# Attention and routed feed-forward kernel: the projection, rotation and split chain of each group about three units earlier, the router's ranks at the group's end

### What is the reference?

```python
# x, ctx: (32, 128, 128) float32; 16 heads of 8; 8 experts, 2 per token
def xattn(q, k, v):                       # q = layernorm(x), k = v = ctx
    q = rotary(q @ Wq.T + bq, 1250)
    k = rotary(k @ Wk.T + bk, 1250)
    v = v @ Wv.T + bv
    scores = einsum('bhqd,bhkd->bhqk', qh, kh) * 8 ** -0.5 - causal * 1e7
    out = einsum('bhqk,bhkd->bhqd', softmax(scores), vh)
    return out @ Wo.T + bo
x = x + xattn(layernorm(x), ctx, ctx)

def ffn(x):
    h = mod(int32(x[:, :2].sum(1)), 8)
    sel = [h, mod(h + 1, 8)]
    y = 0
    for e in range(8):
        w = any(sel == e) / 2
        y += w[:, None] * (relu(x @ W1[e] + b1[e]) @ W2[e] + b2[e])
    return y
out = x + ffn(layernorm(x))
```

### What does the change do?

In every engine's program the work on group `g + 2` moves. The k projections go from units 6 and 8 to 5 and 7, the transposition of x from 10 to 8, the q projections from 12 and 14 to 10 and 12, with the rotations on VectorE beside them. The split of k goes from units 11 to 13 to units 8 to 11; that of q goes from units 0 to 2 of the next group to units 13 to 15. SyncE issues the write of q behind the read of k at the start of the next group, ahead of that batch's maxima rows, and reads q back in the same batch, where it had read it in the one after. The q split of group 1 and its write go ahead of the first step. The ranks of the router go from unit 0 of the group after to unit 14, the places from unit 0 to unit 15 (each one group earlier by number), and the bias sum `add_bo` now stands behind the class chain.

```diff
@@ sync @@
             k_write(1)
+            q_write(1)
             maxima_rows(0, 0)
...
                 if b == 0 and grp(1) is not None:
                     k_read(grp(1), 1 - own, n)
+                    if not (known(n) and n == 0):
+                        q_write(grp(1))
...
                     maxima_rows(n + 1, (k + 1) % CYCLE)
-                if b == 1 and grp(1) is not None:
+                if b == 0 and grp(1) is not None:
                     q_read(grp(1), 1 - own)
...
-                if b == 0 and grp(1) is not None:
-                    q_write(grp(1))
@@ gpsimd @@
             take_part1(1, 0)
+            take_part0(1, 1)
+            take_part1(1, 1)
...
-                    if b == 0:
-                        if u == 0 and grp(1) is not None:
-                            take_part0(grp(1), 1)
-                        if u == 2 and grp(1) is not None:
-                            take_part1(grp(1), 1)
-                        if u == 3 and grp(-2) is not None:
-                            scatter(grp(-2), own, 0)
-                    if b == 1:
-                        if u < 3 and grp(-2) is not None:
-                            scatter(grp(-2), own, u + 1)
-                    if b == 2:
-                        if u == 2 and grp(-1) is not None:
-                            rstd2(grp(-1))
-                        if u == 3 and grp(2) is not None:
-                            take_part0(grp(2), 0)
-                    if b == 3 and u == 1 and grp(2) is not None:
-                        take_part1(grp(2), 0)
+                    if at in (9, 13) and grp(2) is not None:
+                        take_part0(grp(2), at // 12)
+                    if at in (11, 15) and grp(2) is not None:
+                        take_part1(grp(2), at // 12)
+                    if 3 <= at < 7 and grp(-2) is not None:
+                        scatter(grp(-2), own, at - 3)
+                    if at == 10 and grp(-1) is not None:
+                        rstd2(grp(-1))
@@ scalar @@
+            part0(1, 1)
+            part1(1, 1)
...
-                    if b == 0 and grp(1) is not None:
-                        if u == 0:
-                            part0(grp(1), 1)
-                        if u == 1:
-                            part1(grp(1), 1)
-                    if b == 1 and u == 0 and grp(2) is not None:
+                    at = 4 * b + u
+                    if at == 3 and grp(2) is not None:
                         evac_ctxT(grp(2))
-                    if b == 1 and u == 3 and grp(2) is not None:
+                    if at == 6 and grp(2) is not None:
                         norm_x(grp(2), own)
-                    if b == 2 and u == 2 and grp(2) is not None:
+                    if at == 8 and grp(2) is not None:
                         part0(grp(2), 0)
                         evac_xT(grp(2))
-                    if b == 2 and u == 3 and grp(-1) is not None:
+                    if at == 10 and grp(2) is not None:
+                        part1(grp(2), 0)
+                    if at == 11 and grp(-1) is not None:
                         route_norm(grp(-1), 1 - own)
-                    if b == 3 and u == 0 and grp(2) is not None:
-                        part1(grp(2), 0)
+                    if at == 13 and grp(2) is not None:
+                        part0(grp(2), 1)
+                    if at == 15 and grp(2) is not None:
+                        part1(grp(2), 1)
@@ tensor @@
-                    if b == 0 and u == 0 and grp(-2) is not None:
-                        ranks(grp(-2), own)
-                    if b == 0 and u == 2 and grp(1) is not None:
+                    at = 4 * b + u
+                    if at == 2 and grp(1) is not None:
                         project_v(grp(1))
-                    if b == 1 and grp(2) is not None:
-                        if u == 0:
+                    if at == 14 and grp(-1) is not None:
+                        ranks(grp(-1), 1 - own)
+                    if grp(2) is not None:
+                        if at == 3:
                             ctx_transpose(grp(2), own)
-                        if u == 2:
-                            project(grp(2), 0)
-                    if b == 2 and grp(2) is not None:
-                        if u == 0:
-                            project(grp(2), 1)
-                        if u == 2:
+                        if at == 8:
                             x_transpose(grp(2), own)
-                    if b == 3 and u in (0, 2) and grp(2) is not None:
-                        project(grp(2), 2 + u // 2)
+                        if at in (5, 7, 10, 12):
+                            project(grp(2), (5, 7, 10, 12).index(at))
...
-            ranks(NG - 2, (NG - 2) % 2)
@@ vector @@
+                    at = 4 * b + u
+                    if at == 2 and grp(1) is not None:
+                        keep_v(grp(1), 1 - own)
+                    if at == 4 and grp(2) is not None:
+                        stats_x(grp(2), own)
+                    if at in (5, 7, 10, 12) and grp(2) is not None:
+                        i, half = divmod((5, 7, 10, 12).index(at), 2)
+                        rotate(grp(2), i, half)
+                        if half:
+                            add_halves(grp(2), i)
+                    if at == 9 and grp(-1) is not None:
+                        route_stats(grp(-1), 1 - own)
+                    if at == 13:
+                        if grp(-1) is not None:
+                            route_class(grp(-1), 1 - own)
+                        if grp(1) is not None:
                             add_bo(grp(1), 1 - own)
-                        if u == 1 and grp(-1) is not None:
-                            route_class(grp(-1), 1 - own)
+                    if at == 15 and grp(-1) is not None:
+                        route_place(grp(-1), 1 - own)
...
-            route_place(NG - 2, (NG - 2) % 2)
```

More of the change, by code:

```diff
@@ L511, in step @@
                 for u in range(UNITS):
-                    if b == 1 and u == 2 and grp(2) is not None:
+                    at = 4 * b + u
+                    if at == 4 and grp(2) is not None:
                         rstd(grp(2))
                     mask(n, k, u)
-                    if b == 0:
-                        if u == 0 and grp(1) is not None:
-                            take_part0(grp(1), 1)
-                        if u == 2 and grp(1) is not None:
-                            take_part1(grp(1), 1)
-                        if u == 3 and grp(-2) is not None:
-                            scatter(grp(-2), own, 0)
-                    if b == 1:
-                        if u < 3 and grp(-2) is not None:
-                            scatter(grp(-2), own, u + 1)
-                    if b == 2:
-                        if u == 2 and grp(-1) is not None:
-                            rstd2(grp(-1))
-                        if u == 3 and grp(2) is not None:
-                            take_part0(grp(2), 0)
-                    if b == 3 and u == 1 and grp(2) is not None:
-                        take_part1(grp(2), 0)
+                    if at in (9, 13) and grp(2) is not None:
[6 more added lines that the diff above has]
+                        rstd2(grp(-1))
             run_steps(pool, step)
```

### What did one profiled run look like?

How to read it: one execution, slowest core, us unless ns; L and a number is a source line. 1 busy time by engine, 2 the same in 40 slices (tenths; PEclk the granted TensorE clock), 3 DMA queues, 4 the chain that set the end, 5 groups by cost and what they waited for, 6 DMA issues and landing times.

```text
span 492.9 us, 11926 instructions
## 1 busy us (share of the span) xinstructions
PE 398.0 (81%) x3695; PEld 289.3 (59%) x3696; DVE 329.5 (67%) x939; ACT 217.7 (44%) x564; POOL 261.6 (53%) x431
## 2 busy tenths in 40 slices
PE   3548797998889888988886887205999999999993
PEld 1215355555455454554453543105999999999993
DVE  7637666797899698898883873372656656656651
ACT  3412543674666545745652645202334334334330
POOL 6532656577768469676674584430334444444332
PEclk9957989899999889998997997555999999999997
DMA  6295727335546256174386230152111211111100
GB/s 193 69 217 141 170 77 205 75 107 155 110 121 171 54 150 169 32 206 110 119 224 145 73 129 5 43 129 65 35 53 50 62 48 47 59 39 56 55 26 0
DMA packets 50963, 49.24 MB, mean 100 GB/s; under 512 B 7009, under 2 KB 45798, under 8 KB 50928
## 3 DMA queue, kind: packets, MB, share of 16 engines
q1 hardware_dynamic: 47568, 41.95, 32.5%
q0 software_dynamic: 2784, 6.32, 4.0%
q10 hardware_dynamic: 576, 0.53, 0.5%
HBM read 28.44 MB, written 20.53 MB: 99 GB/s over the span
## 4 chain that ended last, share of the span: by engine, by line
PE 47%; DMA 19%; DVE 15%; issue 7%; SPq 5%; POOL 5%; ACT 2%; POOLq 0%; DVEq 0%; ACTq 0%
DMA qst<-q_rows 10%; PE ps_s L892 8%; PE ps_t L892 7%; PE ps_o L903 7%; PE ps_tt L903 7%; DMA qst<-nmh 4%; PE ps_s L733 4%; PE ps_o L770 4%; DVE nmax L1035 3%; PE ps_s L736 3%; PE ps_t L757 2%; SPq L386 2%; POOL rows L471 2%; DMA rows<-xr,rowi 1%; DMA k_rows<-parts_k 1%
## 5 line engine op out<-in xcount | busy, mean ns | idle before, releaser
L460 POOL TENSOR_TENSOR gate<-lnb 128x1 f32<-128x1 f32 x175 | 36.0, 206 | 183.5 <-ACT ex L598 93.0
L598 ACT ACTIVATE ex<-ps_t 128x512 f32<-128x512 f32 x128 | 75.7, 594 | 115.6 <-PE ps_t L757 114.9
L1035 DVE TENSOR_REDUCE nmax<-ps_s 128x4 f32<-128x512 f32 x128 | 87.4, 686 | 49.1 <-PE ps_s L736 48.6
L494 POOL TENSOR_SCALAR_AFFINE_SELECT ex<-ex 128x512 f32<-128x512 f32 x128 | 85.6, 669 | 0.0
L733 PE MATMUL ps_s<-masks 128*128 128x512 bf16 x128 | 53.2, 416 | 28.7 <-DMA qst<-q_rows 21.5
L544 POOL DMA_INDIRECT out<-qst x39 | 52.8, 1353 | 20.7 <-POOL gate L460 13.2
L770 PE MATMUL ps_o<-ex,vaug 128*32 128x128 f32 x1024 | 57.0, 297 | 3.5 <-POOL ex L494 2.0
L757 PE MATMUL ps_t<-qst,kst 98*128 98x256 bf16 x256 | 51.2, 282 | 10.2 <-DMA qst<-nmh 8.8
L736 PEld LDWEIGHTS ps_s<-kst,qst 96*128 96x128 bf16 x512 | 42.8, 104 | 18.7 <-issue 4.6
L736 PE MATMUL ps_s<-kst,qst 96*128 96x128 bf16 x512 | 53.8, 231 | 0.0
L1194 DVE COPY ex<-w 128x1032 f32 x39 | 27.2, 698 | 28.9 <-issue 28.3
(11 more groups left out here) (142 smaller groups left out, 699.9 us busy)
## 6 DMA issues: line engine op xcount, KB each, us to landing
kst<-k_rows SPq DMA_DIRECT2D x16, 384.0 KB, 5.1
qst<-q_rows SPq DMA_DIRECT2D x16, 384.0 KB, 5.7
qst<-rows SPq DMA_DIRECT2D x39, 128.5 KB, 2.0
w<-in_L_ffn_W SPq DMA_DIRECT2D x8, 512.0 KB
k_rows<-parts_k SPq DMA_DIRECT2D x8, 384.0 KB, 2.5
q_rows<-parts_q SPq DMA_DIRECT2D x8, 384.0 KB
ctxb<-in_ctx SPq DMA_DIRECT2D x8, 256.0 KB, 2.9
xin<-in_x SPq DMA_DIRECT2D x8, 256.0 KB, 3.0
```

Source lines behind the costliest of these rows:

```text
L460: return nc.gpsimd.tensor_tensor(gate[:, j:j + 1], lnb[:, 7, 0:1], lnb[:, 7, 0:1], ALU.add)
L494: nc.gpsimd.affine_select(out=e, in_=e, pattern=[[0, UH], [1, L]], compare_op=ALU.is_ge, fill=0.0, base=0, channel_multiplier=-1).then_inc ...
L598: nc.scalar.activation(ex[k % 2][:, u * UH:(u + 1) * UH, :], ps_t[:, u % 2, :].rearrange("p (h l) -> p h l", h=UH), ACT.Exp, scale=SCALE). ...
L1035: nc.vector.tensor_reduce(nmax[k % 2][:, u * UH:(u + 1) * UH], ps_s[:, u % 2, :].rearrange("p (h l) -> p h l", h=UH), AX.X, ALU.max, negat ...
```

### How fast was the old version?

| | |
|---|---|
| time, median of 3 runs | 494.25 us (493.62 to 500.11) |
| span of the profiled execution | 492.9 us |
| PE busy | 398.0 us (81%) |
| DVE busy | 329.5 us (67%) |
| POOL busy | 261.6 us (53%) |
| ACT busy | 217.7 us (44%) |
| chain that ended last, by engine | PE 47%, DMA 19%, DVE 15%, issue 7% |

### Did it help?

Run time went up by 2.8%.

| | before | after |
|---|---|---|
| time, median | 494.15 us (493.62 to 500.11) | 509.84 us (505.92 to 513.16) |
| ratio | | 1.0283, 95% interval 1.0208 to 1.0358 |
| span of the profiled execution | 492.9 us | 508.9 us |
| PE busy | 398.0 us | 403.5 us |
| DVE busy | 329.5 us | 338.8 us |

A forecast was written before the change was run, and what follows sets the result against it. The prediction took TensorE, with short waits, to bound the attention stage. It summed 17.7 (q waits) + 4 (clock) + 4 (end of attention) - 7 (maxima rows) - 3 (ranks) to about 16 us gained, so 478 us, range 468 to 489 us.

The forecast's parts named there:

- The wait for the q stack goes: Attention stage, TensorE's first scores of each new group: nearly all of 17.7 us of waits over seven groups gone.
- The ranks cost 3 us: Ranks at unit 14, close behind unit 13's class chain: PE may wait for VectorE, partly instead of for maxima; 3 us lost.
- The maxima rows cost 7 us: SyncE's queue at group boundaries: write of q ahead of the maxima rows, about 1 us more wait per group, 7 us.
- The clock gives 4 us back: TensorE after the q wait: slow first mask matmul read as a lower clock after idling; an estimated 4 us back.
- The end of the attention stage gives 4 us: GpSimd at attention's end: group 6's four scatters run before the last group's power; about 4 of 4.85 us go.
- The strongest way to the other side: Group boundaries: maxima rows 3 us later, ranks waiting 2 us, in seven groups; 35 us back against 26 gained, about 503 us.

### Why was the prediction wrong?

The forecast was 478 us, with 468 to 489 us as its range; measured were 509.84 us. In the parts:

**The wait for the q stack goes: right. That this gains 17.7 us: wrong, the first step that failed.** From 17.7 us in seven waits it fell to none between 60 and 350 us. The mistake was to take this as a gain of 17.7 us. With ranks and places back at unit 0 of the next group, the write of q back behind the maxima rows and the bias sum back ahead of the class chain, only the early chain and the early read of q are left; with those the kernel took 494.9 us, 0.5% less than the kernel before on the same chip, with an interval that touches 1. The waits of TensorE in the attention stage were then 11.9 us for the maxima, 10.4 us for their rows, 8.4 us for GpSimd's mask and 4.2 us for ScalarE's copy of oT, together 34.9 us, and none was for the q stack; the kernel before had, for the same four and the q stack, 6.5 + 6.2 + 2.0 + 0.9 + 17.7 = 33.3 us. So the sum of the waits stayed, under other names. The likely reason, argued and not shown, is that the other engines used to catch up while TensorE waited for q; no run isolates this, and what the kernel would do with a shorter class chain was not tried.

**The ranks cost 3 us: the second step that failed, too small by a factor of eight.** The ranks are five small matmuls that multiply the one-hot classes `oh`, the result of VectorE's class chain. The prediction saw that at unit 14 they stand behind that chain, which is at unit 13, and "put down 3 us" for it, partly in place of the waits for maxima. It did not set the length of that chain against the slack. The chain is seven operations, one behind the other, 3.30 us in the profile after (143.29 to 146.59 us); TensorE came to the ranks at 142.91 us, before the chain had begun, and stopped 3.81 us there, 24.4 us in seven. The waits for maxima that it was to replace in part were 6.5 us in all, and fell to 2.0 us.

**The maxima rows cost 7 us: the size right by luck, the reason half right.** The wait rose by 7.1 us, from 6.2 to 13.3 us, but that was its size only beside the stop at the ranks: with ranks and places back at unit 0 it was 26.5 us. The write of q ahead of them is one part: with it put behind them again the wait fell to 9.4 us and the ratio to the kernel before from 1.028 to 1.016. The other part was in the change and in no term of the prediction's sum, the third step that failed: the bias sum `add_bo` moved from ahead of the class chain to behind it. SyncE's load of x waits for that sum, and its write of k stands behind that load in the same program. So in the run with ranks, places and write of q put back, the write of k went out at 145.12 us though its data were there at 138.23 us, and TensorE waited 20.7 us for the maxima rows that queued behind k's read; with the sum ahead again this was 10.4 us and the ratio fell from 1.009 to 0.995.

**The main cause of the slowdown** is the class chain of 3.3 us on VectorE, which two consumers now wait for that did not before: the ranks in TensorE's program and, through the sum, SyncE's load of x. While the write of q stays ahead of the maxima rows, undoing one of the two gives nothing. As ratios to the kernel before:

| | sum behind the class chain | sum ahead of it |
|---|---|---|
| ranks at unit 14, places at 15 | 1.028 (the change) | 1.032 |
| both at unit 0 of the next group | 1.030 | 1.001 |
| ranks at unit 14, places at 15; write of q behind the maxima rows | 1.016 | not run |
| both at unit 0 of the next group; write of q behind the maxima rows | 1.009 | 0.995 |

They were not all timed together; each ratio is to the kernel before beside it. In the first two rows each change alone gives nothing back, and both give back 2.7%, the whole loss. The place of the work in the engines' programs did this and not its amount, which is the same in all of them. The last two rows show that the place of the write of q is the third lever on the same maxima rows: it is worth 1.2% with the ranks at unit 14 (the intervals overlap), 2.0% with the ranks back and the sum behind, and 0.6% with both back (the intervals overlap). What stays open is the share of the places on VectorE, which moved together with the ranks in every run but the next. With the ranks alone one unit later (at 15) the kernel took 512.7 us (ratio 1.030): the wait for the classes fell from 32.3 to 18.4 us and the one for the maxima rows rose from 13.3 to 25.8 us. And the sum moved behind the chain in the kernel before, alone, cost 0.3% (interval -0.1 to 0.75%), where the waits for maxima rows rose from 6.2 to 16.6 us and those for the q stack fell from 17.7 to 14.3 us.

The account over the two traces: the waits for classes add 24.4 us, those for maxima rows 7.1 us and for masks 2.1 us; those for q take away 17.7 us, for maxima 4.5 us and for the classes of the last group 0.9 us. That is 10.5 us; TensorE was busy 5.5 us longer. Together 16.0 us, which is the difference of the spans; the smaller waits cancel. The split between waits and busy time is not exact, as 39 mask matmuls of the kernel after left no record in the trace.

**The clock gives 4 us back: it did not.** The prediction took a slow first matmul behind the wait for q as a sign of a lower clock, and counted 4 us for its end. The clock is just as low behind the new stops. The table by stretches shows it for the 4 us behind the ranks in the kernel after, and for 6 us ahead of them (columns: stretch, us, busy us of PE, of its weight loads, of DVE, ACT and POOL, then the granted clock, DMA share, GB/s):

```profile
147.00:151.00 4.00, 4.00 (x32) 2.58 (x31) 3.20 (x10) 1.88 (x4) 2.19 (x5) 0.58 0.65 214
136.00:142.00 6.00, 5.84 (x65) 3.21 (x63) 5.86 (x16) 4.48 (x13) 4.68 (x7) 1.00 0.15 46
```

After the stop of 3.81 us the granted clock was 0.58 of full speed on average, so mostly the level of 1.2 GHz; ahead of it, with TensorE busy 5.84 of 6 us, it was 1.00, which is 2.4 GHz. In the kernel before, the 4 us behind the stop of 3.19 us for the q stack had 0.59. So the stop moved from the q stack to the ranks, and the slow stretch went with it. Over the attention stage the granted clock fell from 0.94 (60 to 310 us before) to 0.90 (60 to 329 us after), so part of the 5.5 us is likely the clock.

**VectorE's longer operations: in no term.** VectorE was busy 9.3 us longer with the same instructions. A cast of 128x4 numbers (`rowi`) took 0.21 us on average before and 0.74 us after, and the first operation behind the router's statistics 0.20 and 0.81 us; in the groups looked at they now run beside a subtraction of 1.15 us on GpSimd, which the change put there, and end about when it ends. What this costs in time no run isolates; in the kernel at 0.995 VectorE was still busy 4.9 us longer than before.

**The end of the attention stage gives 4 us: about 1.3 us.** The prediction expected the four scatters of the group before the last to leave GpSimd free for the last group's power. From the last output projection to the first tile of the feed-forward stage it was 337.62 - 312.10 = 25.5 us before, and 353.64 - 329.39 = 24.2 us after. The scatters no longer hold that power, but then the power waits for the statistics: those begin at 330.62 us, and the power runs at 332.46 us. Only the slack up to the next input was to be won.

**The strongest way to the other side**, at about 503 us, named two of the right places, the ranks and the maxima rows, but its sizes were not met: it had 2 us per group for the ranks, which were 3.5 us, and 3 us per group for the maxima rows, which were about 1 us (7.1 us in all). It kept the full gain of 17.7 us. A time slower by over 2% had been given 0.06.

The Trainium skill, page "TensorE: Matmul & The Clock Gate", section "Part 2: What happens when you issue a matmul", says that the engine pulls weight loads ahead but keeps matmuls in program order; the trace agrees on the order of the matmuls: the scores and the value products behind the ranks ran only from 146.86 us on, though ScalarE and GpSimd had finished their inputs by 143.92 us. Whether a weight load is pulled ahead this stop does not show. The Trainium skill, page "DMA: Bandwidth & Descriptors", section "Anatomy of one DMA — SWDGE (gpsimd) path", says that any semaphore wait is taken on the issuing sequencer, before the transfer is dispatched. The trace agrees for transfers issued by SyncE: the write of k, ready at 141.12 us, stood from 144.52 us (end of the issue of the maxima rows) to 147.82 us behind a load that it has nothing to do with.

### What carries over to other kernels?

When work is moved in a program of several in-order engines, look for each moved piece at who waits for it, and at what stands behind that waiter in its own program: five matmuls that take under 0.3 us together and a load of x brought stops of 3.8 and 3.3 us into work that needed neither. Give a consumer that is not urgent the full length of its producer's chain as slack; one unit of about 2 us is not enough for a chain of 3.3 us. But look in the same way at what the freed engine meets next: giving that slack alone won nothing here, since the maxima rows were late by then. And the sum of the waits for one thing does not say what their removal gains: here 17.7 us of waits were worth at most 1%, as the waits for the other engines grew by as much.

### What did the runs show that was not expected?

Two waits behind one chain can hide each other: mending either left the ratio to the kernel before within 0.4% of the changed kernel's (1.030 and 1.032 against 1.028), where both were worth 2.7%. Experiments that undo one part at a time would have cleared both parts.

A small operation on VectorE can take six times as long in another place of the program: the cast at 150.42 us took 1.08 us beside GpSimd's subtraction, and 0.17 us in most groups of the kernel before.
